# Reloading the first expert group's weight slots in two pieces a unit, with rows of 4 KB, where there were four with rows of 2 KB

### Which function is being tuned?

```python
def _L0_ffn_ref(x, gate_w, gate_b, w1, w2):      # x (8, 512, 256), 32 experts, hidden 1024, 8 tokens an expert
    probs = jax.nn.softmax(jnp.einsum('bsd,ed->bse', x, gate_w) + gate_b, axis=-2)
    vals_t, idx_t = jax.lax.top_k(probs.transpose(0, 2, 1), K)
    ...
    merged = jnp.einsum('bked,bke->bed', tok, vals)           # one row a sequence and expert
    h = jnp.einsum('bei,eih->beh', jnp.concatenate([merged, ones], -1), w1)
    h = jax.nn.gelu(h, approximate=False)
    o = jnp.einsum('bej,ejo->beo', jnp.concatenate([h, ones], -1), w2)
    ...                                                       # o times vals, scattered back to the tokens
```

### What was edited?

The count of pieces a unit goes from 4 (KD * HID // BANK) to 2 (KD). A piece is now one t: 1,024 of a partition's 2,048 values for an expert. The semaphore that counts freed pieces is raised once a stage, after the products of t = 0, c = 1; the second piece waits, as the fourth did, for the end of the group's w1 products. The same bytes are loaded to the same places in the same order of units; which slot holds what doesn't change.

```diff
-QUARTERS = KD * HID // BANK
+HALVES = KD
...
                     elif after == 2 * layer * GROUPS:
 
-                        counts[slot] += 16 * QUARTERS
+                        counts[slot] += 16 * HALVES
                         arrives[slot] = [(self.loaded[slot], counts[slot])]
-                        by_quarters.append([(unit, slot, (self.quarter_done, (QUARTERS - 1) * layer + q + 1)
-                                             if q < QUARTERS - 1 else freed, self.loaded[slot], q, QUARTERS)
-                                            for q in range(QUARTERS)])
-                        if len(by_quarters) == EG // UE:
-                            self.loads[layer].append([load for quarter in zip(*by_quarters) for load in quarter])
+                        by_halves.append([(unit, slot, (self.half_done, (HALVES - 1) * layer + q + 1)
+                                             if q < HALVES - 1 else freed, self.loaded[slot], q, HALVES)
+                                            for q in range(HALVES)])
+                        if len(by_halves) == EG // UE:
+                            self.loads[layer].append([load for same in zip(*by_halves) for load in same])
...
-                                if i == 0 and (t, c) != (KD - 1, 1):
-                                    ins.then_inc(weights.quarter_done, 1)
+                                if i == 0 and (t, c) == (0, 1):
+                                    ins.then_inc(weights.half_done, 1)
```

More of the change, by code:

```diff
@@ L90, in __init__ @@
         self.h_done, self.o_done = m.sem("expert_w1_used"), m.sem("expert_w2_used")
-        self.quarter_done = m.sem("expert_first_w1_quarter_used")
+        self.half_done = m.sem("expert_first_w1_half_used")
         groups = list(range(GROUPS))
@@ L116, in __init__ @@
             held = {u: slot for slot, u in enumerate(in_slot) if u is not None}
-            by_quarters = []
+            by_halves = []
             for unit in units:
```

### What does the profiler show before the change?

The page is one execution under the profiler, slowest core; times in us unless marked ns, Lnnn a source line. Parts: engine busy times, 40 slices in busy tenths (PEclk is TensorE's granted clock), DMA queues, the critical chain, the costliest instruction groups (busy, mean ns, idle before and its releaser), DMA issues. The chain is left out here.

```text
span 586.2 us, 10796 instructions; the slowest of 8 cores (573.5 to 586.2 us)
## 1 busy us (share of the span) xinstructions
PE 481.8 (82%) x4707; PEld 258.5 (44%) x4707; DVE 199.2 (34%) x323; ACT 175.4 (30%) x326; POOL 137.6 (23%) x157
## 2 busy tenths in 40 slices
PE   5987989999999984659989975946979997355997
PEld 5435545454753331113554764945655332111343
DVE  2649979987400000000037479212441000000001
ACT  1566989874300100001114556110222010000110
POOL 0004999884100000000019228500010000000000
PEclk8887778888889996769999987988989998876899
DMA  6950994516899999999902210499439999999991
GB/s 144 306 163 32 272 288 116 186 44 243 324 308 326 342 341 333 342 337 340 339 36 56 40 37 2 136 359 324 194 107 299 333 345 344 330 333 345 346 356 67
DMA packets 37007, 139.45 MB, mean 238 GB/s; under 512 B 10944, under 2 KB 13568, under 8 KB 22880
## 3 DMA queue, kind: packets, MB, share of 16 engines
q1 hardware_dynamic: 36960, 138.76, 71.4%
HBM read 136.59 MB, written 1.11 MB: 235 GB/s over the span
## 5 line engine op out<-in xcount | busy, mean ns | idle before, releaser
L1109 PE MATMUL psum<-expert_slot,moe_merged 128*1 128x512 f32 x512 | 77.1, 695 | 30.2 <-DMA expert_slot<-in_w 30.2
L972 ACT ACTIVATE moe_xln_then_hidden<-psum 128x1024 f32<-128x1024 f32 x16 | 16.4, 1024 | 213.7 <-PE psum L1109 196.7
L174 PE MATMUL psum<-ident 128*128 128x128 f32 x447 | 71.3, 309 | 10.8 <-PEq L63 4.4
L1133 PE MATMUL psum<-expert_slot,moe_hidden_t 128*1 128x256 f32 x768 | 61.0, 410 | 8.3 <-DMA expert_slot<-in_w 7.7
L174 PEld LDWEIGHTS psum<-ident 128*128 128x128 f32 x447 | 57.4, 158 | 19.5 <-issue 14.1
L1022 DVE COPY moe_hidden_t<-psum 128x32 f32<-128x32 f32 x16 | 3.1, 192 | 147.4 <-PE psum L1126 147.4
L684 DVE TENSOR_TENSOR_SCAN ring<-ring,psum 128x1024 f32<-128x1024 f32 x23 | 51.5, 2272 | 3.0 <-PE psum L768 2.9
L1109 PEld LDWEIGHTS psum<-expert_slot,moe_merged 128*1 128x1 f32 x512 | 14.6, 92 | 83.3 <-issue 81.8
L768 PEld LDWEIGHTS psum<-ident,expert_slot 128*128 128x128 f32 x256 | 33.7, 161 | 33.7 <-issue 23.0
L768 PE MATMUL psum<-ident,expert_slot 128*128 128x128 f32 x256 | 42.0, 321 | 4.6 <-DVE expert_slot L349 3.6
L1033 DVE COPY moe_route_t_then_o<-psum 128x256 f32<-128x256 f32 x16 | 6.8, 425 | 111.9 <-PE psum L1133 111.9
(11 more groups left out here) (258 smaller groups left out, 605.3 us busy)
## 6 DMA issues: line engine op xcount, KB each, us to landing
expert_slot<-in_w SPq DMA_DIRECT2D x47, 2048.0 KB, 25.5
moe_expert_slot<-in_w SPq DMA_DIRECT2D x8, 2048.0 KB, 25.6
expert_slot<-in_w SPq DMA_DIRECT2D x24, 512.0 KB, 12.4
c_rep<-bc_scratch SPq DMA_DIRECT2D x12, 128.0 KB, 4.0
expert_slot<-bc_scratch SPq DMA_DIRECT2D x10, 128.0 KB, 4.5
dbc_then_c_rep<-bc_scratch SPq DMA_DIRECT2D x10, 128.0 KB, 4.3
ring<-in_W_inT SPq DMA_DIRECT2D x2, 512.0 KB, 8.1
expert_slot<-expert_slot SPq DMA_DIRECT2D x8, 128.0 KB, 6.0
```

What stands on the lines that cost most here:

```text
L174: nc.tensor.transpose(bank[:, 0:P], ident[:, :], ident[:, :])
L972: nc.scalar.activation(hid[:, :], pair, ACT.Gelu).then_inc(S["gelu"], 1)
L1109: ins = nc.tensor.matmul(h_banks[c][j * EQ:j * EQ + 1, :], merged[:, t, e:e + 1], weights.expert(layer, n, 0, j)[:, t, c * BANK:(c + 1) * ...
L1133: ins = nc.tensor.matmul(bank[6][j * EQ:j * EQ + 1, 0:D], hid_t[:, k, j:j + 1], weights.expert(layer, n, 1, j)[:, k, :], start=(k == 0), s ...
```

### How fast was the old version?

| | before |
|---|---|
| time, median of 3 runs | 609.76 us (588.32 to 613.18) |
| the profiled execution's own time | 587.96 us |
| its span, slowest core | 586.2 us (cores: 573.5 to 586.2) |
| TensorE busy, matmuls | 481.8 us (82%) |
| DMA, HBM read | 136.59 MB, 235 GB/s over the span |
| chain that ended last | DMA expert_slot<-in_w 12%, PE 12% of the span |

### Faster or slower?

Change in run time: +1.6%.

The changed kernel took 598.58 us (median of 5 runs, 596.78 to 609.03) beside 588.56 us before (median of 5, 586.11 to 613.18). The ratio is 1.0157, with a 95% interval of 1.0116 to 1.0197: slower by about 9 us. The medians count every execution; the ratio leaves out those in which one die ran at a lower clock or which lay over 1.5% above the fastest of their kernel. On another chip the same pair gave 595.90 and 587.93 us, ratio 1.0094 (1.0050 to 1.0137).

What follows compares the result with a forecast made beforehand. The prediction took the weights' arrival, over full DMA engines at 344 GB/s, to set both expert stages' ends. From the profiled 587.96 us, 3.2 us won less 1.2 us for the later start gave 586 us, range 582 to 611.

Steps and rivals of the forecast that it cites:

- The weights' arrival sets the end of both stages: In the two expert stages the weights' arrival sets the end; the second's chain of waits holds 41.75 us of expert loads.
- The low rate of the reload: Reloading the first group's two slots runs below 344 GB/s, a cost per row; longer rows win 1.8 us (second stage), 1.4 (first).
- The later start: First piece waits for half the products, not a quarter, about 1.1 us more; charged 0.9 us in first stage, 0.3 in second.
- The time is the stream's: After the first group in each expert stage, a microsecond won or lost in the load stream reaches the end almost whole.
- The way to the other side that was named: Low rate comes from the mix of loads, not rows; nothing won, both stages pay the full late start: about 590 us.
- The range to 611 us: Whole-kernel range 582 to 611 us, drawn to cover recorded times before of 588.32 to 613.18 us; within 2% given 0.93.

### Why was the prediction wrong?

The main cause of the measured outcome, shown: rows of 4 KB with a step of 8 KB in HBM are served unevenly by the 16 DMA engines. In the second stage of the changed kernel the median landing of the load that TensorE first waited for came 2.5 us later than before, the last one 6.2 us later, and the products started with the last (counted from the last load that the change leaves alone). With the same pieces and waits but each expert's piece an unbroken 512 KB (its rows reach other partitions than the products expect, so that this part of the result isn't right, while the work is the same), the kernel took 585.12 us, where the change on the same chip took 595.90 us and the kernel before 587.93 us; the median distance from a load's first to its last landing was 1.5 us there, 7.6 us in the change and 4.0 us in the kernel before (second stage, slowest core).

- **The weights' arrival sets the end of both stages.** Right. In the two stages the changed kernel lost 4.0 and 4.7 us between the last load ahead of the reload and the last products, 8.7 of the 8.8 us between the profiled spans.
- **The low rate of the reload is a cost per row, and rows twice as long give back two thirds of it, 3.2 us in all.** This is the step that failed. A strided packet of 4 KB took 232 ns against 112 ns for one of 2 KB, so the 4 MB took as long as before. Dense packets of 4 KB took 202 ns, packets of 8 KB 390 ns beside them and 398 ns in the kernel with whole loads: per byte within 4%, so between these two hardly a cost per row shows. What the 4 KB pieces pay for is that they read a part of each 8 KB. For the 2 KB rows this is likely but not shown, since no run had them dense. The trace before could not tell the two apart, since there every short row in the stages was also a strided one; the forecast took the length for the cause without a row that separated them.
- **The later start costs 1.2 us.** The gap came, and longer than thought: the DMA share fell to 0.52 over 5 us of the second stage, where the forecast charged 0.3 us. On that core the first reload started 2.6 us later than before, 0.9 us by the change and the rest at a granted clock of 0.81 instead of 1.00. But its price can't be seen. With the late start alone, rows of 2 KB as before, the kernel took 588.21 us, ratio 0.9998 (0.9943 to 1.0052), and with whole loads and a longer gap still 586.54 us. The interval would hide up to 3 us.
- **The time is the stream's.** The forecast counted bytes over all the engines, as if a load ended with the mean. It ends with its last landing. In the second stage of the changed kernel the distance from first to last landing grew from 1.4 us ahead of the strided pieces to 9.2 us in the first whole load behind them, and the last whole load of the stage, almost 100 us later, still had 7.3 us. The forecast had no term for this.
- **The way to the other side that was named** (nothing won, both late starts paid, 590 us) had the direction and half of the mechanism: nothing was won. But the late start isn't what was paid for.
- **The range to 611 us** held the time, but only because it was drawn wide for the scatter between executions. The forecast of 2 us less was wrong in direction.

Why the stride makes some engines slow is left open. While a 4 KB piece is loaded, all its rows come from the same half of every 8 KB, so that some parts of the memory may be asked more than others; this is a guess, and the 2 KB rows, which take a quarter of every 8 KB, spread the landings far less (4.0 us). The Trainium skill, "DMA: Bandwidth & Descriptors", section "Latency and other measured facts", has copies run at half the rate at row steps of 4 MiB that they reach at 512 KiB, and calls channel aliasing an inference. The step here is only 8 KB, and no run here shows which part of the memory or which engine is behind. Nor does one show why only four of the eight cores, one of each pair of neighbours, paid in the first stage of the changed kernel (spreads of 8.6 to 10.5 us there, 2.8 to 5.2 us on the others).

Open too is the size on a given chip: the same change cost 1.57% on one and 0.94% on another, and the two intervals (1.0116 to 1.0197, 1.0050 to 1.0137) barely overlap. And no kernel here had dense rows of 2 KB.

### What carries over to other kernels?

When a stream of loads sets the end, look at the distance between a load's first and last landing beside the mean rate: when they drift apart every later load ends later, and the mean GB/s hardly shows it (347 GB/s behind the reload in the changed kernel, 344 before). Cut a load so that each piece is an unbroken range of HBM, or leave it whole; in these runs a gap of about 3 us in the stream (whole loads, 586.54 us beside 587.11 before) cost less than pieces that take 4 KB of every 8 KB (595.90 beside 587.93). With 2 KB of every 8 KB the time was that of whole loads. If a short row is also a strided one, don't charge the loss to its length until one run has separated them.

### What did the runs show of the hardware that was not expected?

- 4 KB packets took 202 ns dense and 232 and 247 ns at a step of 8 KB, under the same waits and with the same size of load (slowest cores, second stage); 8 KB packets took 398 ns where both slots were reloaded whole.
- A distance of several microseconds between a load's first and last landing, once there, lasted about 100 us of a full queue: in the second stage of the changed kernel it was 9.2 us in the first whole load behind the strided pieces and 7.3 us in the last. The stage's median was 9.2 us, against 1.5 us with dense rows.
- Rows of 2 KB at the same step of 8 KB were as slow per byte (112 ns) but spread the landings far less (median 4.0 to 4.4 us).
- The strided 4 KB rows didn't hurt every core: in the first stage of the changed kernel four cores had packets of 206 to 217 ns and spreads up to 5.2 us, the other four 226 to 246 ns and 8.6 us and more.
- The kernel with whole loads and no pieces ran in 586.54 us, within half a per cent of the one with four pieces a unit (587.11 us): loading in pieces had bought nothing that these runs can measure.
